# One adaptive-attention, reaction and expert layer: other orders of weight splits, expert table and token sends, and the last batch's terms moved from GpSimd to ScalarE and VectorE

**Trace summary.** The page is one execution under the profiler, slowest core; times in us unless marked ns, Lnnn a source line. Parts: engine busy times, 40 slices in busy tenths (PEclk is TensorE's granted clock), DMA queues, the critical chain, the costliest instruction groups (busy, mean ns, idle before and its releaser), DMA issues.

```text
span 145.8 us, 3590 instructions
## 1 busy us (share of the span) xinstructions
PE 125.2 (86%) x1023; PEld 85.5 (59%) x1023; DVE 96.3 (66%) x270; ACT 90.9 (62%) x384; POOL 94.3 (65%) x167
## 2 busy tenths in 40 slices
PE   5999998999999996599998988899789999996100
PEld 5987534656655662437466765576567878874000
DVE  4947669885998872955469776687556676684003
ACT  0323899998889996486287641576456777765100
POOL 6988869999650999753723076667785765666500
PEclk9999999999999999955569999999999999999755
DMA  3659996789995000110100221111554311331042
GB/s 81 189 120 306 183 290 202 278 274 278 342 327 159 2 4 0 37 37 4 55 21 18 57 63 35 55 35 42 131 145 102 112 55 39 94 112 41 0 144 74
DMA packets 13357, 16.57 MB, mean 114 GB/s; under 512 B 2196, under 2 KB 12056, under 8 KB 13241
## 3 DMA queue, kind: packets, MB, share of 16 engines
q1 hardware_dynamic: 10009, 13.27, 31.1%
q0 software_dynamic: 1632, 2.24, 6.2%
q10 hardware_dynamic: 1696, 0.82, 1.9%
HBM read 13.31 MB, written 9.59 MB: 157 GB/s over the span
## 4 chain that ended last, share of the span: by engine, by line
PE 49%; POOL 17%; issue 12%; ACT 6%; DMA 5%; DVE 5%; SPq 3%; POOLq 0%; DVEq 0%
POOL y_lines L668 10%; PE ps_s L1332 9%; PE ps_t L1348 9%; PE ps_m L1366 5%; PE ps_u L1520 4%; POOL w_lo L615 4%; ACT probs L776 4%; PE ps_s L1328 3%; SPq L465 3%; DMA w_nat<-y_lines 2%; POOL w_hi L611 2%; DMA x_tiles<-sorted_du 2%; DMA y_lines<-xT,x_tiles 1%; PE ps_s L1459 1%; PE ps_s L1278 1%
## 5 line engine op out<-in xcount | busy, mean ns | idle before, releaser
L776 ACT ACTIVATE probs<-ps_s,neg_max 128x128 f32<-128x128 f32 x128 | 45.8, 420 | 6.7 <-DVE neg_max L903 6.6
L776 ACT ACTIVATION_READ_ACCUMULATOR probs<-ps_s,neg_max 128x1 f32 x128 | 32.4, 260 | 0.0
L668 POOL DMA_INDIRECT y_lines<-w_nat,x_tiles x24 | 23.8, 992 | 11.9 <-issue 8.3
L903 DVE TENSOR_REDUCE neg_max<-ps_s 128x4 f32<-128x512 f32 x32 | 20.8, 684 | 9.2 <-PE ps_s L1332 8.9
L661 POOL DMA_INDIRECT sorted_du<-pay,place_i x16 | 15.7, 982 | 8.6 <-DVE place_i L1007 3.9
L1348 PE MATMUL ps_t<-ident,probs 128*128 128x128 f32 x128 | 19.5, 297 | 0.5 <-DVE probsT L911 0.4
L1332 PE MATMUL ps_s<-k_slot,qT 32*128 32x512 f32 x64 | 19.9, 702 | 0.0
L1514 PE MATMUL ps_t<-w_sb,hiddenT 128*128 (+1 forms) x100 | 16.9, 292 | 2.2 <-ACT hiddenT L821 1.8
L1514 PEld LDWEIGHTS ps_t<-w_sb,hiddenT 128*128 128x128 f32 x100 | 13.5, 190 | 8.7 <-issue 6.5
L1348 PEld LDWEIGHTS ps_t<-ident,probs 128*128 128x128 f32 x128 | 15.3, 151 | 4.0 <-issue 3.8
L911 DVE COPY probsT<-ps_t 128x512 f32<-128x512 f32 x26 | 16.7, 667 | 1.3 <-PE ps_t L1348 1.2
(11 more groups left out here) (269 smaller groups left out, 249.2 us busy)
## 6 DMA issues: line engine op xcount, KB each, us to landing
sorted_du<-blank_rows SPq DMA_DIRECT2D x1, 5850.0 KB, 22.3
w_nat<-in_L_ffn_W_dram SPq DMA_DIRECT2D x2, 1024.0 KB, 8.9
x_tiles<-sorted_du SPq DMA_DIRECT2D x25, 65.0 KB, 1.9
w_nat<-y_lines SPq DMA_DIRECT2D x3, 256.0 KB, 3.0
x_nat<-in_x_dram SPq DMA_DIRECT2D x2, 256.0 KB, 3.5
cond_w_sb<-in_L_cond_W_dram SPq DMA_DIRECT2D x6, 64.0 KB, 2.5
y_lines<-w_nat,x_tiles POOLq DMA_INDIRECT x24
out_dram<-x_nat SPq DMA_DIRECT2D x3, 128.0 KB, 1.9
```

What stands on the lines that cost most here:

```text
L668: pool.indirect_dma_start(out=y_lines, out_offset=bass.IndirectOffsetOnAxis(ap=x_tile(t)[:, D:D + 1].bitcast(I32), axis=0), in_=y_tile(t), ...
L776: last = nc.scalar.activation(probs[:, n % 3, i, :], ps_s[z][:, T * i:T * i + T], ACT.Exp, bias=neg_max[:, z, i:i + 1], accum_out=row_sum[ ...
L903: nc.vector.tensor_reduce(neg_max[:, n % 2, QC * i:QC * i + QC], s_bank(n, i).rearrange("i (c j) -> i c j", c=QC), AX, ALU.max, negate=True)\
```

**Timings so far.**

| | before |
|---|---|
| time, median of 3 | 148.11 us (148.01 to 149.47) |
| the profiled execution, its span | 147.57 us, 145.8 us |
| busy TensorE / VectorE / ScalarE / GpSimd | 125.2 / 96.3 / 90.9 / 94.3 us |
| attention loop, about 14 to 76 us | granted clock 1.00 from 14 to 61, 0.50 from 62 to 75 |
| end of attention, first expert tiles, 75 to 109 us | granted clock 1.00 |
| rest of the tiles, 109 to 137 us | granted clock 0.99 |
| lines read back, added, stored, 137 to 145.8 us | no TensorE work |

**Computes.**

```python
h  = x @ cond_W[cat] + cond_b[cat]                    # one weight matrix per batch
q, k, v = heads(h @ Wq.T + bq), heads(h @ Wk.T + bk), heads(h @ Wv.T + bv)
s  = (q @ Wq_lsr) @ (k @ Wk_lsr).T / sqrt(32)         # causal mask on s
x1 = x + softmax(s) @ v @ Wo.T + bo
# reflecting second differences of x1, over channels (lap_x) and over tokens (lap_y)
du = zX * lap_x + zY * lap_y + zR * x1 * (1 - x1)
top_vals, top_idx = top_k(du @ Wg, 2);  w = softmax(top_vals)
y  = sum over the 2 experts e of  w_e * ((silu(du @ W1[e]) * (du @ W2[e])) @ W3[e])
out = x1 + y
```

**Modification.**

- GpSimd: the splitting of a quarter of the weights is cut in three calls, a rounding and the rests of its two experts. The third rounding goes ahead of `channel_terms(0)`, the rest of expert 4 ahead of `carry_gates(0)`. `lo_done` now counts experts.
- The second half of the values is copied by VectorE (`late_values`) instead of ScalarE.
- `choose_tiles` moves one step ahead.
- Pair 2: its transposes, its copy, its scores, its ranking, its gates and its places stand earlier on each engine, ahead of the turning of the first expert tile (`turn_x(0)`, `rest_of_x(0)`).
- The last batch: GpSimd's `channel_terms(4)` is gone. ScalarE makes its edges and its reaction (`last_reaction`), VectorE the two sums and products left (`last_terms`).
- Pair 3: its positions go ahead of the up-projection of tile 2 (behind the down-projection of tile 0), its places one tile ahead on VectorE, its gates ahead of ScalarE's part of tile 2.

```diff
@@ -601,20 +603,28 @@
                                    bo_rows[:, :].rearrange("t (a d) -> t a d", a=1).to_broadcast([T, HALF, D]),
                                    ALU.add).then_inc(xbo_done, 1)
 
-            def split_w12(q):
+            def round_w12(q):
 
                 if q == 0:
                     pool.wait_ge(in_w12[0], 16)
                     pool.wait_ge(in_w12[1], 16)
-                pieces = [(e, i) for e in (2 * q, 2 * q + 1) for i in range(2)]
-                for e, i in pieces:
-                    last = pool.tensor_copy(w12_hi[:, e, HID * i:HID * i + HID], w12_nat[:, e, i, :])
+                for e in (2 * q, 2 * q + 1):
+                    for i in range(2):
+                        last = pool.tensor_copy(w12_hi[:, e, HID * i:HID * i + HID], w12_nat[:, e, i, :])
                 last.then_inc(hi_done, 1)
-                pool.wait_ge(hi_done, q + 1)
-                for e, i in pieces:
+
+            def rest_of_w12(e):
+
+                pool.wait_ge(hi_done, e // 2 + 1)
+                for i in range(2):
                     last = pool.tensor_tensor(w12_lo[:, e, HID * i:HID * i + HID], w12_nat[:, e, i, :],
                                               w12_hi[:, e, HID * i:HID * i + HID].bitcast(F32), ALU.subtract)
                 last.then_inc(lo_done, 1)
+
+            def split_w12(q):
+                round_w12(q)
+                rest_of_w12(2 * q)
+                rest_of_w12(2 * q + 1)
 
             def late_slots():
                 pool.wait_ge(k_low, 2)
...
@@ -678,11 +688,13 @@
             split_w12(0)
             late_slots()
             split_w12(1)
+            round_w12(2)
             channel_terms(0)
             add_output_bias(1)
             repeat_du(0)
+            rest_of_w12(4)
             carry_gates(0)
-            split_w12(2)
+            rest_of_w12(5)
             split_w12(3)
             channel_terms(1)
             pool.wait_ge(fill_out, 16)
...
@@ -693,7 +705,6 @@
             send_tokens(1)
             channel_terms(2)
             channel_terms(3)
-            channel_terms(4)
             carry_gates(2)
             send_tokens(2)
             carry_gates(3)
...
@@ -755,14 +766,21 @@
                 act.wait_ge(du_done, u + 1)
                 nc.scalar.activation(pay[:, batches(u), 1, 0:D], pay[:, batches(u), 0, 0:D], ACT.Copy).then_inc(pay_du, 1)
 
-            def copy_v(half):
-                bank = ps_u[:, :] if half else ps_s[1][:, 0:512]
-                act.wait_ge(v_mm, half + 1)
+            def last_reaction():
+
+                u, b = 4, UNIT[4][0]
+                act.wait_ge(x1_done, u + 1)
+                nc.scalar.activation(x1[:, batches(u), 0:D + 2:D + 1], x1[:, batches(u), 2:D:D - 3], ACT.Copy)\
+                    .then_inc(last_edges, 1)
+                nc.scalar.activation(terms(u)[1], x1[:, batches(u), 1:D + 1], ACT.Identity,
+                                     bias=coef[:, 1, b:b + 1], scale=coef[:, 0, b:b + 1]).then_inc(last_react, 1)
+
+            def copy_v():
+                act.wait_ge(v_mm, 1)
                 act.wait_ge(c_zero, 1)
-                first = HALF * QC * half
                 nc.scalar.activation(
-                    v_pad[:, first:first + HALF * QC, :].rearrange("j n (r x) -> j n r x", x=32 + DH)[:, :, :, 0:DH],
-                    bank.rearrange("j (n r d) -> j n r d", r=QR, d=DH), ACT.Copy).then_inc(v_cp, 1)
+                    v_pad[:, 0:HALF * QC, :].rearrange("j n (r x) -> j n r x", x=32 + DH)[:, :, :, 0:DH],
+                    ps_s[1][:, 0:512].rearrange("j (n r d) -> j n r d", r=QR, d=DH), ACT.Copy).then_inc(v_cp, 1)
 
             def exps(n, first, end):
                 b, z = n // 2, n % 2
...
@@ -837,12 +855,10 @@
             act.wait_ge(c_slots, 1)
             copy_q(0)
             slots()
-            copy_v(0)
+            copy_v()
             for n in range(STEPS):
                 if n == 1:
                     copy_q(1)
-                if n == 6:
-                    copy_v(1)
                 if n % 4 == 0 and n >= 8:
                     copy_duT((n - 8) // 4)
                 if n % 4 == 1 and n >= 9:
...
@@ -862,29 +878,30 @@
                     copy_probsT_half(n - 2, 1)
                 exps(n, QC, 2 * QC)
             copy_probsT_half(STEPS - 2, 1)
+            copy_duT(2)
             copy_probsT_half(STEPS - 1, 0)
             spread_inverses(B - 1)
-            copy_duT(2)
             first_residual(3)
             copy_invT(4)
             repeat_du(2)
+            tanh_gap(2)
             round_x(0)
             first_residual(4)
-            tanh_gap(2)
+            last_reaction()
             round_x(1)
             repeat_du(3)
+            tanh_tile(0)
             copy_duT(3)
-            tanh_tile(0)
             round_x(2)
             for t in range(1, TILES + 2):
+                if t == 2:
+                    tanh_gap(3)
                 if t < TILES and t != FIRST:
                     tanh_tile(t)
                 if t == 1:
                     repeat_du(4)
                 if t >= 2:
                     weigh_tile(t - 2)
-                if t == 2:
-                    tanh_gap(3)
                 if t - 1 < TILES:
                     copy_turned(t - 1)
                 if t == FIRST:
...
@@ -933,6 +950,13 @@
                                         cond_bias[:, part].rearrange("d (b a) -> d b a", a=1)
                                         .to_broadcast([D, HALF, T]), ALU.add).then_inc(hT_cp, 1)
 
+            def late_values():
+
+                dve.wait_ge(v_mm, 2)
+                nc.vector.tensor_copy(
+                    v_pad[:, HALF * QC:2 * HALF * QC, :].rearrange("j n (r x) -> j n r x", x=32 + DH)[:, :, :, 0:DH],
+                    ps_u[:, :].rearrange("j (n r d) -> j n r d", r=QR, d=DH)).then_inc(v_cp, 1)
+
             def invert_sums(b):
                 dve.wait_ge(exp_done, 2 * b + 2)
                 nc.vector.reciprocal(inv_sum[:, b, :], row_sum[:, b, :]).then_inc(inv_done, 1)
...
@@ -953,6 +977,16 @@
                 dve.wait_ge(xbo_done, here.start // HALF + 1)
                 nc.vector.tensor_tensor(x1[:, here, 1:D + 1], tail_bank(u)[:, 0:T * n].rearrange("t (b d) -> t b d", b=n),
                                         xbo_all[:, here, :], ALU.add).then_inc(x1_done, 1)
+
+            def last_terms():
+
+                u = 4
+                sides, reacts, reacts_x, _ = terms(u)
+                dve.wait_ge(last_edges, 1)
+                nc.vector.tensor_tensor(sides, x1[:, batches(u), 0:D], x1[:, batches(u), 2:D + 2], ALU.add)\
+                    .then_inc(side_done, 1)
+                dve.wait_ge(last_react, 1)
+                nc.vector.tensor_tensor(reacts_x, reacts, x1[:, batches(u), 1:D + 1], ALU.mult).then_inc(rx_done, 1)
 
             def diffuse_along(u):
                 sides, _, reacts_x, parts = terms(u)
...
@@ -1194,10 +1228,12 @@
                     diffuse((m - 8) // 4)
                 if m % 4 == 1 and m >= 9:
                     rank_experts((m - 9) // 4)
+                if m == 6:
+                    late_values()
                 if m == STEPS - 2:
                     rate_tiles()
+                    choose_tiles()
                 if m == STEPS - 1:
-                    choose_tiles()
                     tabulate_first()
                 row_max(m, 0)
                 if m % 4 == 2 and m >= 6:
...
@@ -1223,19 +1259,20 @@
                 if m >= 2 and not second_half_by_act(m - 2):
                     copy_probsT_half(m - 2, 1)
             diffuse_along(2)
+            diffuse(2)
             copy_probsT_half(STEPS - 2, 0)
-            diffuse(2)
             norm_y(3)
             invert_sums(B - 1)
             count_first()
+            what_first_leave()
             copy_probsT_half(STEPS - 1, 1)
-            what_first_leave()
+            rank_experts(2)
             norm_y(4)
-            rest_of_x(0)
-            rank_experts(2)
+            find_places(2)
             diffuse_along(3)
             diffuse(3)
-            find_places(2)
+            rest_of_x(0)
+            last_terms()
             diffuse_along(4)
             diffuse(4)
             rest_of_x(1)
...
@@ -1247,7 +1284,7 @@
                 if t == FIRST:
                     rest_of_x(SECOND)
                 silu(t)
-                if t == 2:
+                if t == 1:
                     find_places(3)
                 gate_hidden(t)
                 if t == 3:
...
@@ -1477,7 +1514,7 @@
                 if j == 0:
                     pe.wait_ge(x_hi, g + 1)
                 if t == 0:
-                    pe.wait_ge(lo_done, 4)
+                    pe.wait_ge(lo_done, E)
                     pe.wait_ge(exp_done, STEPS)
                 if t == 1:
 
...
@@ -1613,22 +1650,22 @@
             transpose_probs_half(STEPS - 2, 0)
             weigh_values(STEPS - 3)
             transpose_probs_half(STEPS - 2, 1)
+            transpose_du(2)
             start_residual(3)
```

(20 more changed lines are left out.)

**Estimate beforehand.** The prediction took TensorE to set the pace in the attention loop, except for one wait on VectorE and GpSimd. Its sum was 148.1 - 2.7 (wait) - 6.1 (clock) - 0.6 (tail) = 138.7 us, range 137.0 to 142.3.

**Outcome.**

| | before | after |
|---|---|---|
| time, median | 148.79 us (148.01 to 151.00, 4 runs) | 139.09 us (138.82 to 141.25, 4 runs) |
| the profiled execution, its span | 147.57 us, 145.8 us | 138.90 us, 137.2 us |
| busy TensorE / VectorE / ScalarE / GpSimd | 125.2 / 96.3 / 90.9 / 94.3 us | 118.1 / 97.0 / 90.2 / 92.9 us |

What follows compares the result with a forecast made beforehand.

Steps and rivals of the forecast that it cites:

- The main cause: Attention loop: TensorE waits 2.78 us for GpSimd's late terms of unit 1; moving weight splits into GpSimd's gaps nearly removes it.
- The clock's part: Attention loop, about 61.5 to 75 us: without the wait the granted clock does not fall to 0.5, 6.1 us gained.
- the wait's: TensorE's wait before the transposes of the second pair's `du` in the attention loop nearly vanishes, 2.7 us gained.
- The step that failed: GpSimd's first eight sends were to stay hidden by a small margin; no term was given for the first tiles' table.
- The reordered tail: Behind the loop, pair 2's sends start about 2 us sooner and pair 3's about 1 us; counted as 0.6 us gained.
- The slower case of the forecast: Clock falls later anyway, and VectorE's new places hold tiles up by 3 us: 148.5 us; slower by over 1%: 0.03.
- the two large terms: Attention loop: 2.7 us from TensorE's wait nearly vanishing and 6.1 us from the clock not falling behind it.

**Why the prediction was right, and where it was right by luck.**

The prediction was 138.7 us (137.0 to 142.3), and the kernel takes 139.1 us. By its steps:

**The main cause holds.** TensorE stood still for 2.78 us in step 12 of the attention loop, since GpSimd had split weights before it made the terms of batches 2 and 3, and behind that wait the granted clock was 0.50 from 62 to 75 us. GpSimd now does a rounding (1.45 us) and the rests of one expert (1.42 us) in gaps in which it had been idle. The wait is gone and the clock stays at 1.00: from step 12's scores to step 15's it takes 11.24 us instead of 19.90, and these 8.66 us are the whole gain of the profiled execution (147.57 to 138.90 us). With only the splits put back the kernel took 149.7 us, its shortest execution 147.1, with nothing of the gain; with only the splits' order changed the old kernel took 141.7 us against 148.9.

**The clock's part was 5.9 us, forecast as 6.1; the wait's 2.8, forecast as 2.7.** That it was the standing still which brought the clock down was shown by putting 22 transposes without a use into the wait, with GpSimd as late as before: the clock stayed at 1.00, the three steps took 14.03 us instead of 19.90, and the kernel 143.4 us instead of 148.9. In other places the clock also kept its level behind a wait, or fell without a long one, so this shows what brought down this fall and is no rule for others. A page of the Trainium skill, "TensorE: Matmul & The Clock Gate", section "HAM oscillation — how this bites in real kernels", counts the loss as the throttled time times one minus the ratio of 1.2 to 2.4 GHz. For the about 13.6 us at the lower level here (61.5 to 75.1 us) that makes an estimate of 6.8 us; this case's traces show 5.9, and the measured figure stands.

**The step that failed is that GpSimd's sends stay hidden and the table of the first tiles costs nothing.** The prediction said that the first eight sends stay hidden by a small margin, and had no term for that table. In fact the sends aren't hidden: in the changed kernel GpSimd ends the eighth at 68.17 us, 0.55 us after `x1` of batches 4 and 5 is there (67.62), and its terms start only then. With only the splits' order changed, and the choice of the tiles where it stood, the eighth send ends at 68.14 (`x1` is there at 67.40) and the terms start in the middle of VectorE's table. There VectorE's small instructions took 0.34, 0.54, 0.60 and 1.18 us instead of the changed kernel's 0.15, 0.15, 0.33 and 0.15, and TensorE waited 1.96 us for the copies behind them. The change avoids this, because it makes the choice of the tiles (about 0.5 us of VectorE) one step earlier, and the table is done as the terms start. This one moved call is worth about 3 us once the splits are moved: 141.7 us without it and 138.75 with it (two chips); and with the call alone put back into the whole change the best of four runs was 141.9 us, on the chip of the 138.75. In the old kernel, before any of this, the four took 0.30, 0.15, 0.34 and 0.54 us although GpSimd's terms (75.58 to 77.85 us) ran beside them all, so running beside the terms isn't by itself enough for 1.18 us.

A page of the Trainium skill, "SBUF — State Buffer", section "Who interferes with whom", says that a VectorE instruction with two SBUF inputs contends with a GpSimd instruction that reads SBUF, and calls the shared ports an exclusive lock in which the order of issue decides who is blocked. The traces agree in that the table's last instruction, with two inputs, ends 0.02 us after one of GpSimd's, both with the splits' order alone (70.44 and 70.42) and in the old kernel (77.23 and 77.21). They don't agree everywhere: with the splits' order alone that instruction was held beyond the end of the GpSimd instruction that had begun before it (69.18 to 69.78 us), and in the changed kernel with the splits put back the same instruction took 0.15 us inside the first of two GpSimd `tensor_scalar`s,

```profile
76.20 0.15 DVE L1069 SCALAR_TENSOR_TENSOR row_tab<-best_f,far 1x8 int32<-1x8 f32 x1
```

```profile
76.08 0.88 POOL L644 TENSOR_SCALAR react<-x,coef 128x128 f32<-128x128 f32 x2
```

and why that one wasn't held is open. Taking GpSimd's terms away at that moment wasn't tried, so the shared port as the cause of the stretching isn't shown: it is the page's reading beside matching ends, while the moved call's 3 us are measured.

**The reordered tail was forecast at 0.6 us and is worth nothing that shows.** The kernel with only the splits' order and the table's place took 138.75 us (0.927 of the kernel before, 0.922 to 0.932), the whole change 139.1 (0.936, 0.927 to 0.945). All the rest (pair 2 and 3 sooner, the last batch's terms on ScalarE and VectorE, the second half of the values on VectorE) moved pair 2's first send 2.7 us further than the loop's gain, and the end not at all. The second tile loads wait for the row table, made in tile 3, and TensorE reaches that tile sooner only by the loop's gain: tile 0 comes 9.1 us sooner than before, tile 1 only 6.8, as VectorE finds pair 3's places between its two instructions, and the table 8.2. With these places one tile later tile 1 came 2.0 us sooner, pair 3's places 2.3 us later, and the kernel took 139.8 us, 139.05 in the one execution that kept the clock up: a trade, not a gain.

**The slower case of the forecast, 148.5 us, doesn't add up.** It was put together from the clock falling all the same, at 6.1 us, and tiles held up by 3 us; on top of 138.7 us that is 147.8. It did not come: the profiled execution kept the clock at 0.99 to 1.00 until the last tile, and the longest of the four executions, at a mean clock of 0.943 against 0.963 to 0.968, took 141.25 us.

So the two large terms, 2.7 and 6.1 us, were right for the reason given (2.78 and 5.9 measured). Luck lies in two sizes that the forecast didn't see and that cancelled, about 3 us for the table running beside GpSimd's terms, and about 3 us for the moved call that avoids it; and 0.6 us went to a tail that gives nothing.

**What to carry to other kernels.**

Before costing a wait, look at the clock behind it: 2.8 us of standing still cost 8.7. Work that a helper engine does ahead of a deadline belongs into its gaps before the deadline, in pieces small enough to fit. And when a large wait goes, follow each helper engine forward: its work arrives at other moments beside other engines' small instructions, and the next wait (2 us here) may be one that the old trace doesn't show.

**What the runs showed of the hardware that I had not expected.**

- The clock falls behind shorter waits too, and not each time. Behind the 1.96 us wait of the splits alone it was at 0.73 and 0.70 from 72 to 78 us; with the old order and the wait filled, a wait of 1.94 us at the same place of the work was followed by 1.00 throughout. With pair 3's places one tile later it fell behind a wait of 1.30 us, while the kernel after has the same wait of 1.3 us there and kept 1.00 in its profiled execution. With the splits' order and the table's place it fell at 79.0 us behind no single wait over 0.43 us; TensorE had been busy 0.74 us of the microsecond from 77 and 0.57 us of the one from 78.
- It also comes back after very different times: 13 us of busy TensorE before it rose in the old kernel, about 3 us in the kernel with pair 3's places one tile later (0.62 and 0.53 from 84 to 88 us, 1.00 from 88). What makes the difference wasn't tested.
- A clock fall can be cheap: the kernel with the splits' order and the table's place had less than the full clock from 79 to 83 us in its profiled execution (0.51, 0.50, 0.50 and 0.78 by the microsecond) and took 139.2 us, 0.5 us more than the median of its other executions, 138.7.
- Instructions of VectorE on a single partition and 8 elements, 0.15 us each, took up to 1.18 us beside GpSimd's arithmetic on 128 partitions.
